# Turning exponentials and rows by DMA transposes instead of on TensorE, with longer input runs and scores further ahead

## The chip, the cores and the metric

One Trainium2 chip; the kernel runs on 8 of its cores, each with its own 512 of the 4096 output rows and no exchange between cores. The metric is the device time in microseconds of the slowest core.

## The reference

```python
# layer 0: x (4096, 512), adj (4096, 4096)
q = x @ Wq.T + bq; k = x @ Wk.T + bk; v = x @ Wv.T + bv
a = q @ k.T / sqrt(512) + adj + adj
x = layernorm(x + softmax(a, axis=-1) @ v)
# layer 1: 8 heads of 64
feats = einsum('nf,hfd->hnd', x, W)
dense = e_self[:, :, None] + e_neigh[:, None, :]     # products of feats with a_self, a_neigh
dense = where(dense >= 0, dense, 0.2 * dense) + -1e10 * (1 - adj)
out = einsum('hnm,hmd->hnd', softmax(dense, axis=-1), feats) + b
x = layernorm(x + relu(concatenated out))
```

## The kernel before

A core works on 8 tiles of 128 rows: four hold its own rows, and four hold, for each own row, the row of `x` at which that row's `adj` is largest, since the mask of -1e10 leaves only that neighbour in layer 1 (a proof sets a flag; a general path behind it covers other data). Operands of matmuls are split in a high and a low float16 part, and each product is three matmuls (high-high, high-low, low-high). A tile has 8 blocks of 512 keys. For each block TensorE makes the scores (12 matmuls of 512 columns), VectorE adds `adj`, ScalarE takes the exponential, TensorE turns the float32 exponentials in four 128x128 transposes into PSUM, ScalarE and VectorE split them, and TensorE multiplies them with the rows of `x` (12 matmuls, the values). TensorE's order is block by block: turn, values of the block before, scores of a block two tiles ahead less two blocks; small steps stand between them (`Tx`, `Ty`, `Tz`, `Tp` turn a tile's rows by TensorE, `Jq`, `Jv`, `Jf` are its products with weights). The first two tiles' scores run while the columns of `x` (`xT`) and `adj` come in; the rows of `x` (`xn`) come in after that.

Of the kernel before, what the change touches and what calls it, by code (L numbers as in the profile page):

```python
# [26 lines left out]
P = 128  # L27
# [4 lines left out]
def adj_resnorm_kernel(nc, x, x_t, x_own, x_own_t, adj, adj_own, wq, bq, wk, wv_t, bv, w1, b1, a_self, a_neigh, out):  # L32
# [11 lines left out]
    LAG = 2  # L44
    NY = 3
    WARM_UP = 17
# [10 lines left out]
    with ctx:  # L57
# [12 lines left out]
        def dram(name, shape, dt):  # L70
# [7 lines left out]
        y = sb("y", [P, NY, 2, KC, P], F16)  # L78
        mw = sb("m_w1", [P, 2, KC, D], F16)
# [46 lines left out]
        pT = spare[:, 0:2, :].bitcast(F16).rearrange("p s (a j q) -> p s a j q", a=2, j=JB)  # L126
# [11 lines left out]
        head_y = [row[:, 0:NY * P], rowT[:, :, :, :].rearrange("p a c q -> p (a c q)").bitcast(F32)[:, 0:NY * P]]  # L138
# [7 lines left out]
        S = [ps("S0"), ps("S1")]  # L146
        T = [ps("T0"), ps("T1")]
        O = [ps("O0"), ps("O1")]
# [25 lines left out]
        const_set, small_in, bq_in, bq_hi, bias_set = sems("const_set small_in bq_in bq_hi bias_set")  # L174
# [5 lines left out]
        xt_hi, xt_lo, xt_scaled, xt_lo_shared, xn_hi, xn_lo = sems("xt_hi xt_lo xt_scaled xt_lo_shared xn_hi xn_lo")  # L180
# [5 lines left out]
        a_ready, a_hi, a_lo, j_done, b_free = sems("a_ready a_hi a_lo j_done b_free")  # L186
# [3 lines left out]
        pt_done, p_hi, p_lo, pv_done = sems("pt_done p_hi p_lo pv_done")  # L190
# [12 lines left out]
        (g_m_in, g_w_in, g_x_in, g_turned, g_copied, g_feats_done, g_feats_set, g_en_done, g_en_set, g_en_out, g_en_in,  # L203
         g_adj_in, g_chain, g_logits, g_shift, g_exp, g_tr, g_pc, g_mm, g_o, g_res_in, g_res, g_mv, g_rstd, g_norm,
         g_stored) = [sem(f"general_{name}") for name in (
             "m_in", "weights_in", "x1_in", "x1_turned", "x1_copied", "feats_done", "feats_set", "e_done", "e_set",
             "e_out", "e_in", "adj_in", "chain", "logits", "shift", "exp", "turned", "copied", "multiplied", "heads_set",
             "residual_in", "result", "moments", "rstd", "normed", "stored")]
        HEADS = H * OWN

        def if_general(eng, path):

            eng.wait_ge(flag_set, 1)
            with eng.register("proven") as proven:
                eng.reg_load(proven, flag[0:1, 0:1])
                with eng.If_ne(proven, OWN * P):
                    eng.wait_ge(out_done, 16 * OWN)
                    path()
# [30 lines left out]
        def score_at(n, g, b, e):  # L249

            q = (n - b) * G + g - LAG
            return (b + 2 + q // G, q % G) if q >= 0 and b + 2 + q // G < e else None


        LAST_HEAD = {(PICKS, 6): "Hx", (PICKS, 7): "Jq", (PICKS + 1, 0): "Ty"}

        def small_steps(n, g, b, e):

            t, h = n - 1, n + 3
            tail = {}
            if b == 0 and t == LAST:
                tail = {1: "Lz", 2: "Jv", 3: "Nv", 6: "Nf"}
            elif t >= b:
                tail = {1: "Tz", 2: "Jv", 4: "Nv"}
                if winner(t):
                    tail[5] = "Tp"
                    if t < LAST - 1:  # L270
                        tail[6], tail[7] = "Jf", "Nf"
            steps = [(tail[g], t)] if g in tail else []
            if b == 0 and (n, g) == (MAIN, 4):
                steps.append(("Jf", LAST - 1))
            if h < e and h != LAST:
                first = 3 if n > b else 4
                head = {first: "Tx", first + 1: "Jq", first + 2: "Ty"}
                if g in head:
                    steps.append((head[g], h))
            if (n, g) in LAST_HEAD:  # L280
                steps.append((LAST_HEAD[n, g], LAST))
            return steps

        def first_steps(b):

            return [(s, b + k) for k in range(3) for s in ("Tx", "Jq", "Ty")]
# [3 lines left out]
        counted = {"T": 0, "J": 0, "N": 0, "H": 0, "L": 0}  # L290
        for b0, e0 in SEGMENTS:
            every = (first_steps(b0) if b0 else []) + [s for n0 in range(b0, e0 + 1) for g0 in range(G)
                                       for s in small_steps(n0, g0, b0, e0)]
            for s in every:
                at[s] = counted[s[0][0]]
                counted[s[0][0]] += 1
                products_before[s] = counted["J"]

# [16 lines left out]

        def columns(v):
# [3 lines left out]
        def keys_split(eng, count):  # L320

            eng.wait_ge(xt_lo, count)
            if count > XT_SHARED:
                eng.wait_ge(xt_lo_shared, count - XT_SHARED)

# [11 lines left out]
        def rows_free(eng, what, n):  # L337

            b = base(n)
            if what == "head":  # L340
                if n == NY:
                    eng.wait_ge(own_lo, NY)
                elif n >= b + 3:
                    eng.wait_ge(a_ready, at[("Tx", n - 1)] + 1)
            elif what == "tail":
                if n < 2:
                    eng.wait_ge(own_lo, n + 1)
                elif n < b + 2:
                    eng.wait_ge(a_ready, at[("Tx", n)] + 1)
# [28 lines left out]
        def _(sp):  # L378
            def load_rows(what, n):
# [7 lines left out]
                elif what == "head" and own(n):  # L387
                    dst = columns(dst)
                    src = x_own_t[:, t * P:(t + 1) * P].rearrange("(c p) q -> p c q", p=P)
# [6 lines left out]
            def load_adj(n, g):  # L396
                src, t = (adj_own, own_tile(n)) if own(n) else (adj, n - MAIN)
                if n >= base(n) + 2:
                    sp.wait_ge(pt_done, (n - 2) * G + g + 1)
                sp.dma_start(rows[:, n % 2, g * KB:(g + 1) * KB], src[t * P:(t + 1) * P, g * KB:(g + 1) * KB]  # L400
                             ).then_inc(adj_in[n % 2][g], 16)

            def load_xt(g):
                if g >= NXT:
                    keys_split(sp, g - NXT + 1)
                sp.dma_start(xt_stage[g % NXT], x_t[:, g * KB:(g + 1) * KB].rearrange("(c p) k -> p c k", p=P)  # L406
                             ).then_inc(xt_in[g % NXT], 16)

            def load_x(g):
# [4 lines left out]
                elif g > 3:  # L414
                    sp.wait_ge(xn_lo, g - 2)
                sp.dma_start(xn_stage[g], x[g * KB:(g + 1) * KB, :].rearrange("(j p) d -> p j d", p=P)
# [11 lines left out]

            def row_of(v):
                return v.rearrange("(a n) -> a n", a=1).broadcast_to([P, D])  # L430

            def tiles(b, e):
                for n in range(b, e + 1):
                    for g in range(G):
                        if n + 2 < e and not winner(n + 2):
                            load_adj(n + 2, g)
                        if g == 0 and n + 3 < e and not winner(n + 3) and n + 3 != LAST:
# [3 lines left out]
                        if g == 0 and n > b + 1 and winner(n - 2) and own_tile(n - 2) < OWN - 1:  # L441
                            store_out(n - 2)
                        if g == 1 and n > b and winner(n - 1) and own_tile(n - 1) < OWN - 1:
                            load_rows("x1", n - 1)
                        if g == 5 and n > b and not winner(n - 1):
# [3 lines left out]
                        if (n, g) == (0, 0):  # L449
                            sp.wait_ge(m_lo, KC)  # L450
                            sp.dma_start(m_d, mw[:, :, :, :].rearrange("p a c n -> p (a c n)")).then_inc(m_out, 16)
                            keys_split(sp, G)
# [5 lines left out]
                        if b == 0 and (n, g) in EARLY:  # L458
                            load_early(EARLY.index((n, g)))
# [27 lines left out]
            sp.dma_start(bqc[:, :], bq.rearrange("(c p) -> p c", p=P), allow_slow_non_contiguous=True).then_inc(bq_in, 16)  # L487
# [4 lines left out]
            sp.dma_start(bvb[:, :], row_of(bv)).then_inc(small_in, 16)  # L492
            sp.dma_start(b1b[:, :], row_of(b1)).then_inc(small_in, 16)
            sp.dma_start(an[:, :], a_neigh.rearrange("h d -> (h d)").rearrange("(p c) -> p c", c=KC)).then_inc(small_in, 16)
            for g in range(G):
                load_x(g)
            tiles(0, MAIN)
            store_out(LAST)
            sp.wait_ge(m_out, 16)
            for k in range(2):  # L500
                sp.wait_ge(x1_out[k], 16 * OWN // 2)
            sp.wait_ge(out_done, 16 * OWN)

            def general():
# [3 lines left out]
                for g in range(G):  # L508
                    load_adj(MAIN, g)
                    load_adj(MAIN + 1, g)  # L510
                tiles(MAIN, MAIN + NT)
# [11 lines left out]
                sp.dma_start(en_d, g_enT).then_inc(g_en_out, 16)  # L523
                sp.wait_ge(g_en_out, 16)
# [7 lines left out]
                for t in range(OWN):  # L532
                    if t:
                        sp.wait_ge(g_stored, 16 * t)
                    else:
                        sp.wait_ge(g_turned, NT + OWN)
                    sp.dma_start(xr[:, 0, :], x1_d[t * P:(t + 1) * P, :]).then_inc(g_res_in, 16)
                    sp.wait_ge(g_norm, t + 1)
                    sp.dma_start(out[t * P:(t + 1) * P, :], xr[:, 0, :]).then_inc(g_stored, 16)
                sp.wait_ge(g_stored, 16 * OWN)  # L540

            if_general(sp, general)
# [3 lines left out]
        def _(pool):  # L546
# [18 lines left out]
            def gather_adj(n, g):  # L565
                t = own_tile(n)
                pool.wait_ge(idx_set, t + 1)
                pool.wait_ge(pt_done, (n - 2) * G + g + 1)
# [42 lines left out]
            for g in range(G):  # L611
                pool.wait_ge(xn_hi, g + 1)
                pool.tensor_tensor(xn[:, JB * g:JB * (g + 1), 1, :], xn_stage[g], xn[:, JB * g:JB * (g + 1), 0, :],  # L613
                                   ALU.subtract).then_inc(xn_lo, 1)
                if g == G // 2:
# [15 lines left out]
        def _(pe):  # L631
# [8 lines left out]
            def score(n, g):  # L640
                i = score_order(n, g)
                if g == 0 and n >= NY:
                    pe.wait_ge(a_lo, at[("Ty", n)] + 1)
                if n < 2:
                    keys_split(pe, g + 1)
                if i >= 2:
                    pe.wait_ge(add_done, i - 1)
                split_product(S[i % 2][:, :], lambda a, c: y[:, n % NY, a, c, :], lambda b, c: xT[:, g, c, b, :],
                              head_y_lo if i == 0 else None).then_inc(s_done, 1)

            def transpose_exp(n, g):
                k = n * G + g
                pe.wait_ge(exp_done, k + 1)
                if k >= 2:
                    pe.wait_ge(p_lo, k - 1)
                for j in range(JB):
                    mm = pe.transpose(T[k % 2][:, j * P:(j + 1) * P], rows[:, n % 2, g * KB + j * P:g * KB + (j + 1) * P],  # L657
                                      ident[:, :])
                mm.then_inc(pt_done, 1)

            def first_score(b, m, g):

                if (m, g) == (1, G - 1):
                    transpose_exp(b, 0)
                score(b + m, g)

            def values(n, g):
                k = n * G + g
                pe.wait_ge(p_lo, k + 1)
                if n == 0:  # L670
                    pe.wait_ge(xn_lo, g + 1)
                if g == 0 and n >= 2:
                    pe.wait_ge(z_set, n - 1)
# [4 lines left out]
                mm.then_inc(pv_done, 1)  # L678

# [741 lines left out]
```

## Time and profile before

| what | before |
|---|---|
| time, median of 3 runs | 485.03 us (483.79 to 493.12) |
| span of the profiled execution, slowest core | 481.4 us (cores 475.7 to 481.4) |
| TensorE busy | 452.3 us, 94% |
| VectorE, ScalarE, GpSimd busy | 225.4, 160.2, 104.9 us |
| chain that ended last | TensorE 86%, DMA 5%, VectorE 3% |
| granted TensorE clock 24 to 84 us, and 132 to 460 us | 0.79 to 0.82, and 1.00 |
| DMA share 24 to 60 us, and 132 to 180 us | 0.98 to 1.01 (310 to 321 GB/s), and 0.29 |

A busy TensorE need not be at its peak, as the ends of matmuls are modelled. Shares are averages over stages with different limits: what ends last in a stage is read from the chain, the work followed back from the last instruction to what released it.

### The profile page before, as it was taken

How to read it: one execution, taken by the hardware profiler on the slowest of the kernel's cores; microseconds unless marked ns; L12 is line 12 of the kernel's file. 1: busy time of each engine (PE TensorE's matmuls, PEld its weight loads, DVE VectorE, ACT ScalarE, POOL GpSimd, SP SyncE). 2: the span in 40 equal slices, each digit the busy share in tenths (PEclk: the TensorE clock that was granted, in tenths of full speed). 3: DMA queues.
4: the chain of work that ended last, by engine and by line, in shares of the span. 5: the costliest groups of instructions: out<-in, count | busy, mean ns of one | idle time of the engine just before them, and what ended most of it. 6: DMA issues, size and time to landing. Idle time of an engine off the chain costs nothing.

```text
span 481.4 us, 6068 instructions; the slowest of 8 cores (475.7 to 481.4 us)
## 1 busy us (share of the span) xinstructions
PE 452.3 (94%) x2241; PEld 227.7 (47%) x2241; DVE 225.4 (47%) x510; ACT 160.2 (33%) x308; POOL 104.9 (22%) x95
## 2 busy tenths in 40 slices
PE   6699999975999999999999999999999999999991
PEld 4343444432454554554554554545454545555550
DVE  3469897438366545532534241543432333444432
ACT  4546446533152132312322231542131212434320
POOL 0003429673111213211222122122201010101101
PEclk9878888997999999999999999999999999999997
DMA  7999982990232232323121221311221111001001
GB/s 216 230 321 311 312 275 55 256 314 27 65 109 67 66 109 90 94 83 87 44 67 41 69 65 45 109 42 50 64 88 45 44 45 44 23 0 46 0 3 48
DMA packets 25125, 48.98 MB, mean 102 GB/s; under 512 B 2816, under 2 KB 4864, under 8 KB 24960
## 3 DMA queue, kind: packets, MB, share of 16 engines
q1 hardware_dynamic: 21888, 38.02, 26.2%
q0 software_dynamic: 3200, 10.49, 7.6%
q8 instruction: 20, 0.33, 0.3%
q14 instruction: 17, 0.14, 0.1%
HBM read 45.36 MB, written 3.15 MB: 101 GB/s over the span
## 4 chain that ended last, share of the span: by engine, by line
PE 86%; DMA 5%; DVE 3%; SPq 3%; issue 1%; ACT 0%; POOL 0%; POOLq 0%; DVEq 0%
PE S L637 35%; PE O L676 33%; PE B L637 8%; PE T L657 6%; DMA rows<-adj_own 5%; PE A L715 2%; PE T L781 1%; SPq L484 1%; SPq L394 1%; DVE top L1056 1%; SPq L406 0%; DVE cand L1037 0%; PE O L781 0%; PE A L781 0%; SPq L427 0%
## 5 line engine op out<-in xcount | busy, mean ns | idle before, releaser
L676 PE MATMUL O<-x_rows,spare 128*128 128x512 f16 x768 | 178.6, 383 | 8.8 <-DVE spare L1089 8.8
L637 PE MATMUL S<-x_cols,y 128*128 128x512 f16 x768 | 182.6, 393 | 0.6 <-DVE y L1311 0.5
L637 PEld LDWEIGHTS S<-x_cols,y 128*128 128x128 f16 x768 | 77.1, 101 | 98.1 <-issue 29.0
L676 PEld LDWEIGHTS O<-x_rows,spare 128*128 128x128 f16 x768 | 75.3, 99 | 87.9 <-DVE spare L1089 9.8
L1075 DVE CUSTOM_DVE_ANT_0 rows<-S,rows 128x512 f32<-128x512 f32 x64 | 44.2, 690 | 137.8 <-PE S L637 79.8
L841 ACT ACTIVATE spare<-T 128x512 f16<-128x512 f32 x64 | 38.0, 593 | 106.6 <-PE T L657 106.5
L569 POOL DMA_INDIRECT rows<-adj,pick x32 | 31.3, 978 | 160.3 <-PE T L657 152.5
L1089 DVE TENSOR_TENSOR spare<-T,spare 128x512 f16<-128x512 f32 x64 | 43.7, 683 | 38.0 <-ACT spare L841 37.6
L867 ACT ACTIVATE rows<-rows,nbias 128x512 f32<-128x512 f32 x64 | 45.8, 716 | 1.7 <-DVE nbias L1083 1.7
L657 PE MATMUL T<-ident,rows 128*128 128x128 f32 x256 | 38.6, 273 | 0.0
L657 PEld LDWEIGHTS T<-ident,rows 128*128 128x128 f32 x256 | 31.3, 141 | 8.2 <-issue 0.2
L613 POOL TENSOR_TENSOR x_rows<-x_rows 128x2048 f16<-128x2048 f32 x7 | 29.3, 4210 | 8.1 <-ACT x_rows L841 8.1
L841 ACT ACTIVATE x_rows<-x_rows 128x512 f16<-128x512 f32 (+2 forms) x18 | 21.5, 1198 | 25.3 <-DMA x_rows<-x 11.1
L586 POOL TENSOR_TENSOR ve<-mv,eps 128x1 f32<-128x1 f32 x12 | 2.3, 191 | 123.3 <-DVE mv L1109 102.6
L841 ACT ACTIVATE rowT<-A 128x512 f16<-128x512 f32 x15 | 8.9, 596 | 57.1 <-PE A L715 57.1
L637 PE MATMUL B<-m_w,rowT 128*128 128x512 f16 x96 | 22.0, 379 | 0.0
L1037 DVE MAX8 cand<-rows 128x8 f32<-128x512 f32 x24 | 15.8, 685 | 10.8 <-DMA rows<-adj_own 10.8
L637 PE MATMUL B<-wv,rowT 128*128 128x512 f16 x84 | 19.3, 379 | 0.0
L609 POOL TENSOR_TENSOR x_cols<-x_rows,x_cols 128x1024 f16<-128x1024 f32 x3 | 7.9, 2643 | 45.4 <-ACT x_rows L841 45.4
L1042 DVE FIND_INDEX8 cidx<-cand,rows 128x8 uint32<-128x512 f32 x24 | 16.2, 684 | 0.0
L841 ACT ACTIVATE row<-B 128x512 f32<-128x512 f32 x5 | 3.0, 597 | 39.0 <-PE B L637 39.0
L637 PEld LDWEIGHTS B<-m_w,rowT 128*128 128x128 f16 x96 | 9.4, 98 | 11.3
(151 smaller groups left out, 306.0 us busy)
## 6 DMA issues: line engine op xcount, KB each, us to landing
rows<-adj_own SPq DMA_DIRECT2D x32, 256.0 KB, 11.7
x_rows<-x SPq DMA_DIRECT2D x7, 1024.0 KB, 15.7
x_rows<-x_t SPq DMA_DIRECT2D x4, 1024.0 KB, 15.9
spare<-x_t SPq DMA_DIRECT2D x2, 1024.0 KB, 14.0
wv<-x_t SPq DMA_DIRECT2D x2, 1024.0 KB, 14.0
spare<-adj_own SPq DMA_DIRECT2D x8, 256.0 KB, 3.4
x_rows<-wq SPq DMA_DIRECT2D x4, 256.0 KB, 6.6
x_rows<-wk SPq DMA_DIRECT2D x4, 256.0 KB, 6.9
```

Of the source, the lines that this page charges most:

```text
L569: pool.indirect_dma_start(out=rows[:, n % 2, g * KB:(g + 1) * KB], out_offset=None, in_=adj.rearrange("n (g k) -> (n g) k", k=KB), in_offs ...
L613: pool.tensor_tensor(xn[:, JB * g:JB * (g + 1), 1, :], xn_stage[g], xn[:, JB * g:JB * (g + 1), 0, :], ALU.subtract).then_inc(xn_lo, 1)
L637: mm = pe.matmul(psum, sta(a, k), mov(b, k), start=(k + a + b == 0), stop=(k == KC - 1 and a == 1))
L657: mm = pe.transpose(T[k % 2][:, j * P:(j + 1) * P], rows[:, n % 2, g * KB + j * P:g * KB + (j + 1) * P], ident[:, :])
L676: mm = pe.matmul(O[n % 2][:, :], pT[:, k % 2, a, j, :], xn[:, g * JB + j, b, :], start=(g + j + a + b == 0), stop=(g == G - 1 and j == JB ...
L715: mm = pe.transpose(A[:, c * P:(c + 1) * P], src[:, c * P:(c + 1) * P], ident[:, :])
L841: return nc.scalar.activation(dst, src, ACT.Copy, scale=scale)
L867: nc.scalar.activation(piece, piece, ACT.Exp, bias=nbias[:, n % 2:n % 2 + 1], scale=2.0, accum_out=psums[:, n % 2, g:g + 1]).then_inc(exp_ ...
L1037: dve.max(cand[:, n % 2, g, :], scanned(n, g)).then_inc(cand_set, 1)
L1042: dve.max_index(cidx[:, n % 2, g, :], cand[:, n % 2, g, :], scanned(n, g)).then_inc(place_set, 1)
L1075: dve.tensor_tensor_reduce(out=piece, in0=S[i % 2][:, :], in1=piece, scale=1.0, scalar=-3.0e38, op0=ALU.add, op1=ALU.max, accum_out=pmax[: ...
L1089: dve.tensor_tensor(pT[:, k % 2, 1].rearrange("p j q -> p (j q)"), T[k % 2][:, :], pT[:, k % 2, 0].rearrange("p j q -> p (j q)"), ALU.subt ...
```

## The change

- Exponentials: ScalarE and VectorE split them before the turn, in rows in SBUF (`pr`, three slots), and one DMA transpose a block, issued by SyncE, turns both halves (128x1024 float16, 256 KB) into `pT`, three slots instead of two. The 64 groups of four TensorE transposes are gone.
- Rows (`Tx`, `Tz`, `Tp`) are split first and turned by a DMA transpose too; `Ty` is gone, since `Jq` makes the turned product directly, in 48 matmuls of 128 columns instead of 12 of 512. The last tile's attention rows (`Lz`) and, for the first three tiles, the head stay as they were.
- Scores have four PSUM banks instead of two, and stand two whole tiles ahead of the values, before them in each step.
- `WARM_UP` is 0 instead of 17 transposes. `x`, its transpose and `bq` come laid out by the host so that a partition reads 8 KB (2 KB for own rows) in one run. Half of the rows' blocks of `x` are loaded within the first tile's steps, and their low parts are split between VectorE and GpSimd.

```diff
-    WARM_UP = 17
+    NP = 3
+    WARM_UP = 0
...
-        pT = spare[:, 0:2, :].bitcast(F16).rearrange("p s (a j q) -> p s a j q", a=2, j=JB)
+        pT = [spare[:, s, :].bitcast(F16).rearrange("p (a j q) -> p a j q", a=2, j=JB) for s in range(2)] + [third]
...
-        S = [ps("S0"), ps("S1")]
         T = [ps("T0"), ps("T1")]
+        S = [ps("S0"), ps("S1")] + T
...
+            def turn_exp(k):
+
+                sp.wait_ge(p_lo, k + 1)
+                if k == 0:
+                    keys_split(sp, G)
+                elif k >= NP:
+                    sp.wait_ge(pv_done, k - NP + 1)
+                dst = pT[k % NP][:, :, :, :].rearrange("p a j q -> p (a j) q")
+                sp.dma_start_transpose(dst, pr[:, k % NP].rearrange("p a m -> p (a m)")).then_inc(p_turned[k % NP], 16)
+
+            def turn_row(step):
+
+                sp.wait_ge(row_lo, at[step] + 1)
+                if products_before[step]:
+                    sp.wait_ge(j_evicted, products_before[step])
+                sp.dma_start_transpose(rowT[:, :, :, :].rearrange("p a c q -> p (a c) q"),
+                                       row_halves.rearrange("p a d -> p (a d)")).then_inc(row_turned, 16)
...
-                sp.dma_start(xt_stage[g % NXT], x_t[:, g * KB:(g + 1) * KB].rearrange("(c p) k -> p c k", p=P)
+                sp.dma_start(xt_stage[g % NXT], x_t_blocks[g].rearrange("p (c k) -> p c k", c=KC)
...
             def values(n, g):
                 k = n * G + g
-                pe.wait_ge(p_lo, k + 1)
+                pe.wait_ge(*turned(k))
...
-                        mm = pe.matmul(O[n % 2][:, :], pT[:, k % 2, a, j, :], xn[:, g * JB + j, b, :],
+                        mm = pe.matmul(O[n % 2][:, :], pT[k % NP][:, a, j, :], xn[:, g * JB + j, b, :],
...
+                    if what == "Jq":
+                        for jc in range(KC):
+                            for c in range(KC):
+                                for a, b in ((0, 0), (0, 1), (1, 0)):
+                                    mm = pe.matmul(A[:, jc * P:(jc + 1) * P], mw[:, a, c, jc * P:(jc + 1) * P],
+                                                   rowT[:, b, c, :], start=(c + a + b == 0), stop=(c == KC - 1 and a == 1))
...
             def tiles(b, e):
                 for n in range(b, e + 1):
                     for g in range(G):
-                        if b * G < n * G + g < e * G:
-                            transpose_exp(n, g)
+                        block_of = score_at(n, g, b, e, 0)
+                        if block_of:
+                            score(*block_of)
                         if n * G + g > b * G and (n < e or g == 0):
                             values(*divmod(n * G + g - 1, G))
-                        block_of = score_at(n, g, b, e)
-                        if block_of:
-                            score(*block_of)
...
+            def exp_hi(k):
+                n, g = divmod(k, G)
+                act.wait_ge(exp_done, k + 1)
+                if k >= NP:
+                    act.wait_ge(*turned(k - NP))
+                scaled(pr[:, k % NP, 0], rows[:, n % 2, g * KB:(g + 1) * KB], 1.0).then_inc(p_hi, 1)
...
+            def exp_lo(k):
+                n, g = divmod(k, G)
                 dve.wait_ge(p_hi, k + 1)
+                dve.tensor_tensor(pr[:, k % NP, 1], rows[:, n % 2, g * KB:(g + 1) * KB], pr[:, k % NP, 0], ALU.subtract
+                                  ).then_inc(p_lo, 1)
```

## Rows read from the trace of the kernel before

**Rows 1.** The chain in order of time: start us, us, what (92 to 141 us).

```profile
92.19 15.22 DMA rows<-adj_own
110.14 3.22 DVE top L1056
...
133.04 2.59 PE O L676 x12
135.63 2.59 PE S L637 x12
138.65 2.59 PE O L676 x12
```

**Rows 2.** Groups of instructions, 132 to 440 us: busy us, mean ns | idle before.

```profile
L715 PE MATMUL A<-ident,row 128*128 128x128 f32 x48 | 7.2, 272 | 0.0
...
L637 PEld LDWEIGHTS B<-m_w,rowT 128*128 128x128 f16 x84 | 8.2, 98 | 9.9
```

**Rows 3.** The page's DMA issues: KB each, median us from issue to landing.

```profile
spare<-adj_own SPq DMA_DIRECT2D x8, 256.0 KB, 3.4
```

More of the change, by code:

```diff
@@ L29, with adj_resnorm_kernel @@
 LN2 = 0.6931471805599453
-def adj_resnorm_kernel(nc, x, x_t, x_own, x_own_t, adj, adj_own, wq, bq, wk, wv_t, bv, w1, b1, a_self, a_neigh, out):
+def adj_resnorm_kernel(nc, x, x_n_blocks, x_t_blocks, x_own, x_own_t_blocks, adj, adj_own, wq, bq, wk, wv_t, bv, w1, b1, a_self, a_neigh, out):
     N, D = x.shape
@@ L137, in adj_resnorm_kernel @@
             "p (a c n) -> p a c n", a=2, c=KC)
-        head_y = [row[:, 0:NY * P], rowT[:, :, :, :].rearrange("p a c q -> p (a c q)").bitcast(F32)[:, 0:NY * P]]
+        head_y = [row[:, 0:NY * P], y_rows[:, 0:NY * P]]
         W_AT = 3 * JB
@@ L189, in adj_resnorm_kernel @@
         s_done, add_done, nb_chain, nb_set, exp_done = sems("s_done add_done nb_chain nb_set exp_done")
-        pt_done, p_hi, p_lo, pv_done = sems("pt_done p_hi p_lo pv_done")
+        p_hi, p_lo, pv_done = sems("p_hi p_lo pv_done")
+        p_turned = [sem(f"p_turned{k}") for k in range(NP)]
         rs_set, rinv_set, z_set = sems("rs_set rinv_set z_set")
@@ L215, in if_general @@
                 eng.reg_load(proven, flag[0:1, 0:1])
+                if last is not None:
+                    last()
                 with eng.If_ne(proven, OWN * P):
@@ L266, in small_steps @@
             elif t >= b:
[L267 to L271, printed above, removed]
-            steps = [(tail[g], t)] if g in tail else []
+                tail = {1: "Tz", 3: "Jv", 5: "Nv"}
+            steps = [(tail[g], t)] if g in tail else []
+            if b == 0 and winner(t):
+                if g == 5:
+                    steps.append(("Tp", t))
+                if g == 7 and t < LAST - 1:
+                    steps.append(("Jf", t))
+            if b == 0 and g == 1 and winner(t - 1) and t - 1 < LAST - 1:
+                steps.append(("Nf", t - 1))
             if b == 0 and (n, g) == (MAIN, 4):
@@ L284, in first_steps @@
         def first_steps(b):
-            return [(s, b + k) for k in range(3) for s in ("Tx", "Jq", "Ty")]
+            return [(s, b + k) for k in range(3) for s in ("Tx", "Jq")]
         at = {}
@@ L324, in keys_split, with rows_split, row_is_turned, average_read @@
                 eng.wait_ge(xt_lo_shared, count - XT_SHARED)
+        def rows_split(eng, count):
+            eng.wait_ge(xn_lo, count)
+            eng.wait_ge(xn_lo_shared, count)
+        def row_is_turned(step):
+            return row_turned, 16 * (at[step] + 1)
+        def average_read(eng, n):
+            if n == LAST:
+                eng.wait_ge(z_set, 1)
+            else:
+                eng.wait_ge(row_lo, at[("Tz", n)] + 1)
         def rows_landed(eng, what, n):
@@ L432, in tiles @@
             def tiles(b, e):
+                for k in range(NP - 1):
+                    turn_exp(b * G + k)
                 for n in range(b, e + 1):
@@ L436, in tiles @@
                             load_adj(n + 2, g)
+                        if n * G + g + NP - 1 < e * G:
+                            turn_exp(n * G + g + NP - 1)
+                        for step in small_steps(n, g, b, e):
+                            if step[0][0] == "T":
+                                turn_row(step)
+                        if n == 0 and g < KC:
+                            load_x(KC + g)
+                        if (n, g) == (0, 4):
+                            load_small()
                         if g == 0 and n + 3 < e and not winner(n + 3) and n + 3 != LAST:
@@ L457, in tiles @@
                             load_weight(k + 2)
-                        if b == 0 and (n, g) in EARLY:
-                            load_early(EARLY.index((n, g)))
+                        if b == 0 and (n, g) == (1, 1):
+                            load_early(0)
+                        if b == 0 and (n, g) in EARLY[:G - 1]:
+                            load_early(EARLY.index((n, g)) + 1)
                         if b == 0 and (n, g) == (2, 4):
@@ L491, in _, with last_stores @@
                 load_adj(1, g)
[L492 to L495, printed above, removed]
+            for g in range(4):
                 load_x(g)
             tiles(0, MAIN)
[L498 to L502, printed above, removed]
+            def last_stores():
+                store_out(LAST)
+                sp.wait_ge(m_out, 16)
+                for k in range(2):
+                    sp.wait_ge(x1_out[k], 16 * OWN // 2)
+                sp.wait_ge(out_done, 16 * OWN)
             def general():
@@ L510, in general @@
                     load_adj(MAIN + 1, g)
+                for k in range(3):
+                    turn_row(("Tx", MAIN + k))
                 tiles(MAIN, MAIN + NT)
@@ L612, in _ @@
                 pool.wait_ge(xn_hi, g + 1)
-                pool.tensor_tensor(xn[:, JB * g:JB * (g + 1), 1, :], xn_stage[g], xn[:, JB * g:JB * (g + 1), 0, :],
-                                   ALU.subtract).then_inc(xn_lo, 1)
-                if g == G // 2:
+                for j in range(JB // 2, JB):
+                    ins = pool.tensor_tensor(xn[:, JB * g + j, 1, :], xn_stage[g][:, j, :], xn[:, JB * g + j, 0, :],
+                                             ALU.subtract)
+                ins.then_inc(xn_lo_shared, 1)
+                if g == 3:
                     gather_rows("head", PICKS)
@@ L649, in score @@
+                split_product(S[i % len(S)][:, :], lambda a, c: y[:, n % NY, a, c, :], lambda b, c: xT[:, g, c, b, :],
                               head_y_lo if i == 0 else None).then_inc(s_done, 1)
[L651 to L665, printed above, removed]
             def values(n, g):
                 k = n * G + g
-                pe.wait_ge(p_lo, k + 1)
+                pe.wait_ge(*turned(k))
                 if n == 0:
-                    pe.wait_ge(xn_lo, g + 1)
+                    rows_split(pe, g + 1)
                 if g == 0 and n >= 2:
-                    pe.wait_ge(z_set, n - 1)
+                    average_read(pe, n - 2)
@@ L696, in small @@
                 elif step == ("Jf", LAST - 1):
-                    split_product(S[0][:, :], lambda a, c: rowT[:, a, c, :], lambda b, c: mw[:, b, c, :]).then_inc(j_done, 1)
-                elif what[0] == "T":
-                    if i >= 1:
-                        pe.wait_ge(a_lo, i)
-                    if what == "Tx":
-                        k = fills[("head", n)][0]
-                        rows_landed(pe, "head", n)
-                        src = xr[:, k, :]
-                    elif what == "Ty":
-                        pe.wait_ge(b_free, at[("Jq", n)] + 1)
-                        src = row[:, :]
-                    elif what == "Tz":
-                        pe.wait_ge(z_set, n + 1)
-                        src = row[:, :]
-                    else:
-                        pe.wait_ge(x1_set, at[("Nv", n)] + 1)
-                        src = xr[:, n % 2, :]
-                    for c in range(KC):
-                        mm = pe.transpose(A[:, c * P:(c + 1) * P], src[:, c * P:(c + 1) * P], ident[:, :])
-                    mm.then_inc(a_ready, 1)
+                    last_winner(2)
+                    last_winner(3).then_inc(j_done, 1)
                 elif what[0] == "J":
@@ L728, in small @@
                         pe.wait_ge(ws_lo, 2 * KC)
-                    weight = wv if what == "Jv" else mw
-                    split_product(B[:, :], lambda a, c: rowT[:, a, c, :], lambda b, c: weight[:, b, c, :]
-                                  ).then_inc(j_done, 1)
+                    if what == "Jq":
+                        for jc in range(KC):
+                            for c in range(KC):
+                                for a, b in ((0, 0), (0, 1), (1, 0)):
+                                    mm = pe.matmul(A[:, jc * P:(jc + 1) * P], mw[:, a, c, jc * P:(jc + 1) * P],
+                                                   rowT[:, b, c, :], start=(c + a + b == 0), stop=(c == KC - 1 and a == 1))
+                        mm.then_inc(j_done, 1)
+                    else:
+                        weight = wv if what == "Jv" else mw
+                        split_product(B[:, :], lambda a, c: rowT[:, a, c, :], lambda b, c: weight[:, b, c, :]
+                                      ).then_inc(j_done, 1)
             def tiles(b, e):
@@ L785, in _ @@
             for m, g in first_scores:
-                first_score(0, m, g)
+                score(m, g)
             tiles(0, MAIN)
@@ L793, in general @@
                 for m, g in first_scores:
-                    first_score(MAIN, m, g)
+                    score(MAIN + m, g)
                 tiles(MAIN, MAIN + NT)
@@ L882, in attended @@
                 act.wait_ge(rinv_set, n + 1)
-                nc.scalar.activation(row[:, :], O[n % 2][:, :], ACT.Copy, scale=rinv[:, n % 2:n % 2 + 1]).then_inc(z_set, 1)
+                row_free(("Tz", n))
+                nc.scalar.activation(row_halves[:, 0, :], O[n % 2][:, :], ACT.Copy, scale=rinv[:, n % 2:n % 2 + 1]
+                                     ).then_inc(row_hi, 1)
             def attended_last():
@@ L941, in tiles @@
             def tiles(b, e):
-                for k in range(LAG):
+                for k in range(NP):
                     exponent(b, k)
+                    if k < NP - 1:
+                        exp_hi(b * G + k)
+                if b == 0:
+                    xn_high(1)
                 for n in range(b, e + 1):
@@ L947, in tiles @@
                             attended(n - 1)
-                        if n * G + g + LAG < e * G:
-                            exponent(*divmod(n * G + g + LAG, G))
-                        if n < e:
-                            exp_hi(n, g)
-                        if n == 0 and g < G // 2:
-                            xn_high(G // 2 + g)
+                        if n * G + g + NP < e * G:
+                            exponent(*divmod(n * G + g + NP, G))
+                        if n * G + g + NP - 1 < e * G:
+                            exp_hi(n * G + g + NP - 1)
+                        for step in small_steps(n, g, b, e):
+                            small(step)
+                        if n == 0 and g + 2 < G:
+                            xn_high(g + 2)
                         if b == 0 and weight_chunk(n, g) is not None:
                             weight(weight_chunk(n, g))
-                        for step in small_steps(n, g, b, e):
-                            small(step)
             for o in range(KC):
@@ L985, in _ @@
                 xt_high(g)
-            for g in range(G // 2):
-                xn_high(g)
+            xn_high(0)
             tiles(0, MAIN)
@@ L1121, in small @@
                 elif what[0] == "T":
-                    dve.wait_ge(a_hi, at[step] + 1)
-                    if what == "Ty":
-                        for c in range(KC):
-                            ins = dve.scalar_tensor_tensor(out=y[:, n % NY, 1, c, :], in0=A[:, c * P:(c + 1) * P],
-                                                           scalar=c8[:, c:c + 1], in1=y[:, n % NY, 0, c, :],
-                                                           op0=ALU.add, op1=ALU.subtract)
-                        ins.then_inc(a_lo, 1)
-                    else:
-                        lo_part(rowT[:, 1].rearrange("p c q -> p (c q)"), A[:, :], ROW_UP,
-                                rowT[:, 0].rearrange("p c q -> p (c q)")).then_inc(a_lo, 1)
+                    dve.wait_ge(row_hi, at[step] + 1)
+                    if what == "Tz":
+                        lo_part(row_halves[:, 1, :], O[n % 2][:, :], rinv[:, n % 2:n % 2 + 1], row_halves[:, 0, :]
+                                ).then_inc(row_lo, 1)
+                    else:
+                        src = rows_at if what == "Tp" else xr[:, fills[("head", n)][0], :]
+                        lo_part(row_halves[:, 1, :], src, ROW_UP, row_halves[:, 0, :]).then_inc(row_lo, 1)
+                elif what == "Jq":
+                    dve.wait_ge(y_full, queries.index(n) + 1)
+                    dve.tensor_tensor(y[:, n % NY, 1], columns(y_rows), y[:, n % NY, 0], ALU.subtract
+                                      ).then_inc(j_evicted, 1)
                 elif step == ("Jv", LAST):
@@ L1255, in tiles @@
                             find(g // 2)
+                        for step in small_steps(n, g, b, e):
+                            small(step)
+                        if n == 0 and g + 2 < G:
+                            xn_low(g + 2)
                         if b == 0 and weight_chunk(n, g) is not None:
                             weight_lo(weight_chunk(n, g))
-                        for step in small_steps(n, g, b, e):
-                            small(step)
                         if g == G - 1 and n < e:
@@ L1284, in _ @@
                         ).then_inc(own_lo, 1)
-            scan_pair(0, [largest])
             for ic in range(KC):
@@ L1314, in _ @@
             for i, (m, g) in enumerate(first_scores):
-                first_add(0, m, g)
+                if m == 1 and g >= G - 2:
+                    if g == G - 1:
+                        exp_lo(0)
+                        xn_low(0)
+                        exp_lo(1)
+                    largest(m, g)
+                    places(m, g)
+                add(m, g)
                 if m == 0 and g + 2 < G:
                     xt_low(g + 2)
-                if i % 2 and i // 2 + 1 < G:
+                if i % 2 and i // 2 + 1 < G - 1:
                     scan_pair(i // 2 + 1)
@@ L1396, with blocks @@
     R = x.shape[0] // CORES
+    def blocks(a):
+        return np.ascontiguousarray(a.transpose(0, 2, 1, 3).reshape(a.shape[0], 128, -1))
     same = {
         "x": x,
-        "x_t": np.ascontiguousarray(x.T),
+        "x_n_blocks": blocks(x.reshape(-1, 4, 128, 512)),
+        "x_t_blocks": blocks(x.T.reshape(4, 128, -1, 512).transpose(2, 0, 1, 3)),
         "adj": adj,
         "wq": np.ascontiguousarray(inputs["L0_gnn_Wq"]),
-        "bq": np.ascontiguousarray(inputs["L0_gnn_bq"]),
+        "bq": np.ascontiguousarray(np.asarray(inputs["L0_gnn_bq"]).reshape(4, 128).T),
         "wk": np.ascontiguousarray(inputs["L0_gnn_Wk"]),
```

219 lines of the change are left out of this document (119 added, 100 removed).

## The prediction

> From about 116 us on, the chain is TensorE alone: values and scores of 2.59 us each, block after block. Between the end of the scores at 138.22 and the values at 138.65 lie 0.43 us, the four transposes of a block [rows 1]. The change takes them out: 63 blocks at 0.43 us are 27 us, all on the path. The row transposes go as well; twelve groups from `row` hold 7.2 us in this stretch alone, and the six from `xr` about half as much, so some 9 us more [rows 2].
>
> Against that, `Jq` needs 48 weight loads instead of 12. At 98 ns each [rows 2] that is up to 4.7 us instead of 2.59, so up to 10 us for five of them; I take 8. In the stretch from 92 to 116 us the chain runs over a DMA (15.22 us) and the search for the largest (3.22 us) rather than over TensorE [rows 1]. More score banks, scores placed ahead of the values and longer input runs should win back about a quarter of that, say 5 us; I count nothing for the warm-up. Sum: 485 - 27 - 9 + 8 - 5 = 452 us.
>
> The turns must keep up. One moves 256 KB; a plain load of that size lands in 3.4 us on a quiet queue [rows 3]. Three slots allow a period of (landing + 2.59 + about 1) / 3, which is 2.3 us by that landing, below the 5.2 us of scores and values and also below the 2.59 us of the last two tiles, where no scores are left. The strongest way to the other side is that a transpose takes four times as long as the plain load, 13.6 us: the period is then 5.7 us, the blocks with scores lose their gain, and the 16 without lose about 43 us, which ends near 510 us.
>
> I predict 452 us, with a range of 436 to 475 us; the chances are 0.74 for faster by over 2%, 0.11 for within 2%, and 0.15 for slower by over 2%.

## The result, and the profile after

| what | before | after |
|---|---|---|
| time, median | 488.29 us of 4 runs (483.79 to 493.12) | 429.56 us of 4 runs (429.48 to 430.25) |
| ratio after to before | | 0.8866, 95% interval 0.8845 to 0.8887 |
| span of the profiled execution, slowest core | 481.4 us | 427.3 us (cores 420.0 to 427.3) |
| TensorE busy | 452.3 us, 94% | 401.5 us, 94% |
| DMA packets, bytes | 25125, 48.98 MB | 100484, 69.67 MB |

The kernel became 11.3% faster, about 55 us by the ratio; 452 us, some 33 us less, was forecast. The granted TensorE clock of some cores lies at 0.81 over a long stretch early in some executions, on core 0 of the profile before from 36 to 84 us; so the two traces are compared below on core 7 of the kernel before (480.3 us, full clock there) and core 5 of the changed one (427.3 us), and experiments also by the mean span of the cores whose mean clock is 0.96 or more ("cores at full clock": 478.3 us before, 26 cores of 13 runs on one chip; 424.7 us after, all 32 cores of 4 runs).

The chain of the changed kernel in order of time (start us, us, what) answers to the last lines of [rows 1]:

```profile
200.66 2.68 PE A L782 x48
203.34 2.59 PE T L711 x12
205.93 2.59 PE O L734 x12
208.52 2.59 PE T L711 x12
```

A step of scores (T and S are both score banks now) and values is 5.18 us; the 0.43 us of transposes between them are gone. L782 is the new `Jq`: 48 matmuls in 2.68 us. Its groups, with shapes kept apart, 108 to 265 us (busy us, mean ns | idle before), answer to [rows 2]:

```profile
L782 PE MATMUL A<-rowT,m_w 128*128 128x128 f16 x240 | 15.6, 230 | 3.8 <-DMA rowT<-row 3.8
...
L782 PEld LDWEIGHTS A<-rowT,m_w 128*128 128x128 f16 x240 | 15.1, 104 | 5.2 <-DMA rowT<-row 4.3
```

The 240 weight loads of five `Jq` still take about 100 ns each, as in [rows 2], but they overlap each other and the matmuls: 4.23 us for the first `Jq`, which ran after a wait at a granted clock of 0.50 and then 0.80, and 2.68 us for each of the others on the chain, not 48 times 98 ns.

The DMA issues of the changed kernel (KB each where given, median us from issue to landing) answer to [rows 3]:

```profile
spare<-adj_own SPq DMA_DIRECT2D x8, 256.0 KB, 4.3
...
spare<-p_rows SPq DMA_TRANSPOSE x43, 3.7
...
p_third<-p_rows SPq DMA_TRANSPOSE x21, 3.3
rowT<-row SPq DMA_TRANSPOSE x15, 3.2
```

A turn of 256 KB lands in 3.2 to 3.7 us by the median, as fast as the plain load of that size above it (4.3 us). The Trainium skill, in "Advanced Engine Details and Errata", section "X-Bar Transpose (TRN2)", says that transposing DMAs are as fast as regular ones; in landing time this trace agrees. Around 100 us it was not so quick, as the chain of the changed kernel shows:

```profile
98.76 5.58 SPq L444
104.39 6.43 DMA rowT<-row
```

From 96 to 108 us the DMA share was 1.25; issuing one turn kept SyncE's queue for 5.58 us, the turn of a row behind it landed 6.43 us after its issue began, and TensorE waited 3.8 us for it.

Stretches of core 7 of the kernel before, and then of core 5 of the changed one (stretch and length in us, busy us of each engine with its instructions, granted clock, DMA share, GB/s):

```profile
17.00:33.00 16.00, 10.39 (x71) 5.75 (x68) 9.51 (x18) 7.86 (x11) 0.00 (x0) 0.79 0.98 294
33.00:73.00 40.00, 39.22 (x180) 17.28 (x178) 38.31 (x83) 20.09 (x15) 11.96 (x6) 1.00 0.94 279
73.00:125.00 52.00, 37.62 (x163) 17.79 (x164) 24.49 (x55) 22.38 (x32) 32.26 (x9) 0.87 0.47 150
125.00:340.00 215.00, 215.00 (x1091) 109.61 (x1090) 92.14 (x224) 64.60 (x155) 43.20 (x48) 1.00 0.24 74
```

```profile
17.00:33.00 16.00, 15.40 (x112) 8.27 (x111) 14.41 (x24) 11.17 (x14) 0.00 (x0) 1.00 0.98 308
33.00:73.00 40.00, 40.00 (x187) 18.12 (x186) 39.59 (x83) 22.64 (x22) 13.44 (x8) 1.00 0.86 279
73.00:125.00 52.00, 45.79 (x241) 22.50 (x239) 42.27 (x80) 26.76 (x46) 26.21 (x17) 0.97 0.99 213
125.00:340.00 215.00, 215.00 (x1141) 103.31 (x1139) 92.40 (x231) 68.49 (x170) 51.70 (x54) 1.00 0.62 138
```

From 125 us on TensorE is full in both; there only work taken from it can shorten the time. Before 125 us it idled and its clock fell in the kernel before (0.79 and 0.87), and much less in the changed one (1.00 and 0.97). What TensorE waited for over the whole span, first on core 7 of the kernel before, then on core 5 of the changed one (us in total, times, longest):

```profile
PE T L657 <- ACT rows L867: 7.8, 1, 7.8
PE O L676 <- DVE spare L1089: 7.3, 4, 3.2
PE T L781 <- DVE m_w L1016: 5.1, 1, 5.1
```

```profile
PE A L818 <- DVE x_rows L1081: 7.0, 1, 7.0
PE A L782 <- DMA rowT<-row: 3.8, 1, 3.8
PE T L711 <- DVE pmax L1140: 1.9, 1, 1.9
```

The 7.0 us are the time before the first weights; before, a wait of 1.7 us and the warm-up of 3.9 us filled it up to the first product at 5.6 us. The other three waits of the kernel before, 20.2 us, all lie ahead of 125 us: ScalarE's first exponentials stood in its queue behind four blocks of rows of `x` (7.8), the values waited for split exponentials (7.3), and the head for low parts that stood in VectorE's queue behind searches of `adj` not yet landed (5.1). After such waits the granted clock was 0.50 for a while (the lower of its two levels, 1.2 GHz; from 80 to 83 us, for one), and three of the blocks there took 4.1 to 4.5 us by the timeline, where others took 2.75.

By the timeline, at 125 us the kernel before had done 20 score blocks and 5 value blocks, the changed one 25 and 8, and each one `Jq`: eight blocks of 2.59 us, 20.7 us ahead. From there the kernel before still had 58 groups of exponential transposes and 19 of rows, 77 at 0.435 us, 33.5 us. Together this is 54.2 us; the spans of these cores differ by 53.0 us.

### The profile page after: what moved, and what is told of

The parts are those of the page before. It is cut to its first block, busy times and chain, and to the rows that moved or that the text cites. A ratio compares the mean times of both kernels' runs of the same rounds, so it can differ in the third digit from the quotient of the medians.

```text
span 427.3 us, 5803 instructions; the slowest of 8 cores (420.0 to 427.3 us)
## 1 busy us (share of the span) xinstructions
PE 401.5 (94%) x2068; PEld 190.9 (45%) x2068; DVE 229.2 (54%) x511; ACT 159.8 (37%) x316; POOL 103.2 (24%) x103
## 2 busy tenths in 40 slices
DMA packets 100484, 69.67 MB, mean 163 GB/s; under 512 B 85856, under 2 KB 85856, under 8 KB 98272
## 3 DMA queue, kind: packets, MB, share of 16 engines
q1 hardware_dynamic: 97248, 58.74, 58.3%
## 4 chain that ended last, share of the span: by engine, by line
PE 64%; DVE 14%; DMA 10%; issue 5%; SPq 4%; ACT 2%; POOL 0%; DVEq 0%; POOLq 0%; ACTq 0%
PE O L734 29%; PE T L711 13%; PE S L711 12%; PE B L711 6%; DMA wv<-x_t_blocks 4%; PE A L782 3%; DMA rowT<-row 3%; DVE cidx L1107 2%; DVE rows L1140 2%; SPq L444 2%; DMA x_rows<-x_n_blocks 2%; DVE x_cols L1081 2%; DVE cand L1102 1%; DVE p_rows L1160 1%; DMA spare<-p_rows 1%
## 5 line engine op out<-in xcount | busy, mean ns | idle before, releaser
L734 PE MATMUL O<-x_rows,spare 128*128 128x512 f16 x516 | 117.9, 379 | 0.3 <-DMA spare<-p_rows 0.3
L711 PE MATMUL T<-x_cols,y 128*128 128x512 f16 x384 | 87.5, 379 | 1.9 <-DVE pmax L1140 1.9
L711 PE MATMUL S<-x_cols,y 128*128 128x512 f16 x384 | 87.5, 379 | 0.6 <-DVE y L1385 0.6
L734 PEld LDWEIGHTS O<-x_rows,spare 128*128 128x128 f16 x516 | 50.4, 98 | 61.2 <-DMA spare<-p_rows 0.8
L1160 DVE TENSOR_TENSOR p_rows<-rows,p_rows 128x512 f16<-128x512 f32 x64 | 49.5, 776 | 30.2 <-ACT p_rows L896 29.8
L734 PE MATMUL O<-x_rows,p_third 128*128 128x512 f16 x252 | 57.8, 379 | 0.5 <-DMA p_third<-p_rows 0.5
L711 PEld LDWEIGHTS T<-x_cols,y 128*128 128x128 f16 x384 | 37.3, 98 | 46.6 <-DVE pmax L1140 2.4
L711 PEld LDWEIGHTS S<-x_cols,y 128*128 128x128 f16 x384 | 37.4, 98 | 46.0 <-issue 0.9
L896 ACT ACTIVATE p_rows<-rows 128x512 f16<-128x512 f32 x64 | 40.2, 628 | 30.6 <-DMA spare<-p_rows 19.4
L734 PEld LDWEIGHTS O<-x_rows,p_third 128*128 128x128 f16 x252 | 24.5, 98 | 30.3 <-DMA p_third<-p_rows 1.0
```

Of the source, the lines that this page charges most:

```text
L711: mm = pe.matmul(psum, sta(a, k), mov(b, k), start=(k + a + b == 0), stop=(k == KC - 1 and a == 1))
L734: mm = pe.matmul(O[n % 2][:, :], pT[k % NP][:, a, j, :], xn[:, g * JB + j, b, :], start=(g + j + a + b == 0), stop=(g == G - 1 and j == JB ...
L896: return nc.scalar.activation(dst, src, ACT.Copy, scale=scale)
L1160: dve.tensor_tensor(pr[:, k % NP, 1], rows[:, n % 2, g * KB:(g + 1) * KB], pr[:, k % NP, 0], ALU.subtract).then_inc(p_lo, 1)
```

## The experiments

**The kernel before without TensorE's turns of exponentials** (no DMA in their place).

```diff
...
-                        if b * G < n * G + g < e * G:
-                            transpose_exp(n, g)
...
-                scaled(pT[:, k % 2, 0].rearrange("p j q -> p (j q)"), T[k % 2][:, :], 1.0).then_inc(p_hi, 1)
+                scaled(pT[:, k % 2, 0].rearrange("p j q -> p (j q)"), rows[:, n % 2, g * KB:(g + 1) * KB], 1.0).then_inc(p_hi, 1)
...
```

> The kernel before with one thing left out: TensorE no longer turns the exponentials, and ScalarE and VectorE split the unturned ones straight into the tile that the values read, so the averages are made from unturned exponentials and the output is not the reference's. No DMA turns are added, and the start stays as it was. Theory 1 (the 64 groups of transposes, 0.43 us each between scores and values, lie on the path from about 125 us to the end, and about five of them in the start, which waits for something else): 25 to 28 us less than before, about 457 to 460 us. Rival (most of the gain of the whole change comes from the order of the start, and the transposes partly fill time in which TensorE would wait for ScalarE or VectorE): at most 10 us less, 475 us or more.

Measured 469.33 us beside 493.87 us of the kernel before, ratio 0.9526 (0.9473 to 0.9579), 24.5 us less; cores at full clock 454.9 us (4 cores) beside 477.8 us (10), 22.9 us less. Its chain in order of time:

```profile
233.65 2.59 PE O L674 x12
236.24 2.59 PE S L637 x12
238.83 2.59 PE O L674 x12
241.42 2.59 PE S L637 x12
```

The step is 5.18 us here too, so from there on the transposes had lain on the path at their full price. The rival's 10 us is ruled out. The gain is a little under the 25 to 28 us expected.

**The changed kernel with the early searches put back in VectorE's queue.**

```diff
+            scan_pair(0, [largest])
             for ic in range(KC):
                 dve.wait_ge(m_hi, ic + 1)
...
-            scan_pair(0)
+            scan_pair(0, [places])
```

> The changed kernel with one part undone: the first two searches for the largest adj stand again ahead of the low parts of the product of the query and key weights in VectorE's queue. Theory 1 (in the kernel before TensorE sat idle for 5.1 us there, since VectorE's queue is in order and waited for adj, and then ran at half clock for some matmuls; the start is on the path): 4 to 7 us more than the changed kernel, 434 to 437 us. Rival (the values wait for the rows of x anyway, so that an earlier start is swallowed later): at most 1 us more, 429 to 431 us.

Measured 431.45 us; cores at full clock 424.7 us, as in the changed kernel. Its waits of TensorE, slowest core:

```profile
PE T L711 <- DVE pmax L1140: 2.9, 1, 2.9
PE T L836 <- DVE m_w L1081: 1.3, 1, 1.3
```

The wait for `m_w` came back with 1.3 us only. By the timeline the first scores began at 32.42 us instead of 28.83, and that was swallowed later: the rival held.

**The changed kernel with four blocks of rows of `x` ahead of ScalarE's first exponentials.**

```diff
...
-            xn_high(0)
+            for g in range(G // 2):
+                xn_high(g)
             tiles(0, MAIN)
```

> The changed kernel with one part undone: ScalarE takes the high parts of the first four blocks of the rows of x, and so waits for their loads, ahead of the first exponentials again, as before; loads and all else stay changed. Theory 1 (in the kernel before an undisturbed core's TensorE sat idle for 7.8 us behind this, and the four score banks do not cover it because VectorE's adds wait behind the first splits of exponentials): 4 to 8 us more than the changed kernel, 434 to 438 us. Rival (scores two tiles ahead fill the wait): at most 2 us more, under 432 us.

Measured 430.71 us; cores at full clock 425.6 us. The rival held: 0.9 us more on those cores.

**The changed kernel with scores after the values and two blocks later.**

```diff
-                        block_of = score_at(n, g, b, e, 0)
-                        if block_of:
-                            score(*block_of)
                         if n * G + g > b * G and (n < e or g == 0):
                             values(*divmod(n * G + g - 1, G))
+                        block_of = score_at(n, g, b, e, LAG)
+                        if block_of:
+                            score(*block_of)
```

> The changed kernel with one part undone on TensorE alone: in each step the values come first and then the scores, which stand two tiles less two blocks ahead, as before; the four banks stay. Theory 1 (the scores far ahead are what TensorE does at the start while the first values wait for exponentials, turns and rows of x): 3 to 8 us more than the changed kernel, 433 to 438 us. Rival (TensorE is kept busy without them, and the same scores are only done later): at most 1 us more, 429 to 431 us.

Measured 431.11 us; cores at full clock 426.8 us. Between the two: 1.5 us more by the median, 2.1 us on cores at full clock.

**The changed kernel with these three undone together, and the low parts of the rows of `x` on GpSimd alone.** The three diffs above and this one:

```diff
...
-                for j in range(JB // 2, JB):
-                    ins = pool.tensor_tensor(xn[:, JB * g + j, 1, :], xn_stage[g][:, j, :], xn[:, JB * g + j, 0, :],
-                                             ALU.subtract)
-                ins.then_inc(xn_lo_shared, 1)
+                pool.tensor_tensor(xn[:, JB * g:JB * (g + 1), 1, :], xn_stage[g], xn[:, JB * g:JB * (g + 1), 0, :],
+                                   ALU.subtract).then_inc(xn_lo_shared, 1)
...
```

> The changed kernel with four parts of its start undone together: the first searches ahead of the low parts of the weight product in VectorE's queue, the first four high parts of the rows of x ahead of the exponentials in ScalarE's queue, scores after values and two blocks later, and the low parts of the rows of x on GpSimd alone in one instruction a block. DMA turns, long runs, load order and no warm-up stay. The first three alone cost 1 to 2 us each. Theory 1 (the order of work in the start is worth about 17 us, and its parts stand in for one another, so that one alone shows little): 12 to 18 us more than the changed kernel, 442 to 448 us. Rival (that gain of the start comes from what stays here: the load order, the long runs, the missing warm-up): at most 5 us more, 435 us or less.

Cores at full clock took 436.0 us (18 cores), 11.3 us more than the changed kernel's 424.7 us; the medians, 465.09 beside 494.91 us of the kernel before, are not compared, since in each execution some cores were at about 0.92. TensorE's waits on core 7, a core at full clock:

```profile
PE O L731 <- DMA spare<-p_rows: 13.7, 4, 8.0
PE A L815 <- DVE x_rows L1077: 6.5, 1, 6.5
PE T L833 <- DVE m_w L1077: 0.7, 1, 0.7
```

The values now wait 13.7 us for the first turns, whose exponentials stand behind the rows of `x`. The rival's 5 us is passed clearly; the measured value is just under theory 1's 12 to 18. That the parts stand in for one another is not shown by it, as the low parts on GpSimd alone were not run by themselves, and the other three add up to 3.0 us on cores at full clock. VectorE's subtractions for the low parts of the exponentials, first on that core and then on core 5 of the changed kernel (ns, min/median/max):

```profile
L1156 DVE TENSOR_TENSOR p_rows<-rows,p_rows x64: 658/685/4542, 72.2 to 410.2; 128x512 f16<-128x512 f32 x64
L1160 DVE TENSOR_TENSOR p_rows<-rows,p_rows x64: 656/692/1641, 69.2 to 398.9; 128x512 f16<-128x512 f32 x64
```

The first two on that core took 4.0 and 4.5 us, while GpSimd subtracted whole blocks of the rows of `x` at about 4.1 us each; the first turn went out at 76.18 us, as the first of the two ended. In the changed kernel, where GpSimd takes half a block in two short pieces, none took more than 1.64 us on core 5.

**The changed kernel with the 17 start transposes, and then, on one other chip, that kernel and the changed kernel again.**

```diff
-    WARM_UP = 0
+    WARM_UP = 17
```

> The changed kernel with one part undone: 17 float32 transposes of the identity on TensorE at the start, as before. Theory 1 (the warm-up only lets the first matmuls run at full clock, and the granted clock of the rest is not set by it): mean granted clock 0.98 to 0.99 on most cores, 428 to 431 us. Rival (the warm-up brings on the lower granted clock that most cores of the kernel before show from about 33 us on): mean clock about 0.92 on most cores and 445 to 452 us.

> The changed kernel as it is, beside the two others on the same chip. Theory 1 (the 17 transposes at the start bring on the lower granted clock): cores at 0.98 to 0.99, 429 to 431 us. Rival (the lower clock belongs to the chip that ran it, since the kernel with four parts of the start undone and no transposes had it too): some cores at about 0.92 in most executions, 445 to 451 us.

> The changed kernel with the 17 transposes at the start, beside the changed kernel on the same chip. Theory 1: some cores at about 0.92 in nearly every execution, about 448 us, 17 to 20 us over the changed kernel. Rival: the same clocks and the same time as the changed kernel, within 2 us.

With the transposes 447.83 us, and 447.72 us in the second set; without them, beside the second set, 429.14 us (0.8657 of the kernel before there, 0.8575 to 0.8739), with one of four executions at 503.6 us. Cores of one execution of the second set with them (span, mean clock):

```profile
core 0: 419.6 us, clock 0.990
core 1: 422.2 us, clock 0.993
core 2: 445.7 us, clock 0.921
core 3: 445.1 us, clock 0.924
```

Of its cores 28 of 48 and then 18 of 48 were at about 0.92; of the changed kernel's, beside the second set, none of 32 (the four of one die in the 503.6 us were at 0.81). Cores at full clock took 422.7 us with the transposes and 423.8 us without: there their removal costs 1 us. The one execution with them in which all cores were at full clock took 427.13 us.

**The kernel before without them**, on that chip, the same edit.

> The kernel before with the 17 transposes at the start left out and nothing else. Theory 1: most cores at 0.96 to 0.98 instead of 0.92 to 0.93, and 480 to 486 us beside about 494 us of the kernel before. Rival: clocks and time of the kernel before, within 3 us.

Measured 497.52 us, ratio 0.9949 (0.9891 to 1.0008); cores at full clock 478.6 us beside 478.3 us. Cores at about 0.92 were 28 of 96, beside 70 of 104 of the kernel before; 8 more in each lay lower, at 0.81 to 0.88. The time followed the rival, the number of cores at 0.92 did not. What brings the low clock on stays open; the 54 us between cores at full clock do not come from it.

## Why the prediction was wrong

**Main cause of the gain: shown.** TensorE is full from 125 us until the last tile's tail, and the change takes its turning away. Without the transposes of exponentials alone, and with nothing in their place, the kernel before took 469.3 us beside 493.9 us, 24.5 us less (22.9 us on cores at full clock, those with a mean granted clock of 0.96 or more). The row transposes, 20 groups of about 0.435 us in the trace, add some 8.7 us; that part is read from the trace and was not run alone. The prediction took 27 us for the exponentials' transposes and 9 us for the rows'. The first was a little high, but its price of 0.43 us a block was right: a step of one block of scores and one of values fell from about 5.62 to 5.18 us. The 9 us came out near partly by luck: the two parts named for it, 7.2 us and about half as much, make 10.8, they are busy time of 0.6 us a group where the chain has 0.435, and they hold 18 of the 20 groups.

**The turns keep up: right.** The prediction took 3.4 us for the landing of a DMA turn, from a plain load of that size, and called 13.6 us the way to a slower kernel, near 510 us (its own terms, with the gain of the exponentials gone, are 485 - 9 + 8 - 5 + 43 and give 522). The turns landed in 3.2 to 3.7 us by the median, and after 125 us TensorE waited for them 0.3 us in all; before that it waited 3.8 us for the turn of a row and 0.5 us for one of exponentials.

**First failed step: the start, forecast at 5 us, gave about 18.** The prediction looked at 92 to 116 us alone and took a quarter of the chain's waits there, a DMA of 15.22 us and a search of 3.22 us. In the trace the changed kernel is eight blocks of 2.59 us ahead at 125 us, 20.7 us; seven groups of transposes gone by then are 3.0 us of it, and 17.7 us are the start. The kernel before idled 5.1 us ahead of the head's products, 7.8 us ahead of the first exponentials' turn and 7.3 us ahead of values, and its clock was 0.79 and 0.87 in the stretches around these waits. The first of them lies before the stretch that was looked at; the second does not show on the slowest core, the one profiled for the prediction, since that core ran at a granted clock of 0.81 from 36 to 84 us and was still busy with scores when an undisturbed one had run dry. With the early searches, the rows of `x` ahead of the exponentials, the later scores and the low parts on GpSimd alone put back together, cores at full clock took 436.0 us instead of 424.7 us: 11.3 us of the start are these four parts of the order of work together, shown (not side by side; in the later set on another chip the changed kernel was at 423.8 us, and the kernel before differed by up to 1.6 us between chips). The first three put back singly gave kernels of 431.45, 430.71 and 431.11 us beside 429.56 us, at most 2 us each. Whether the parts cover for one another or the fourth carries most of it stays open: it was not run alone, and with the four put back VectorE's subtractions for the exponentials, 0.69 us by the median, took up to 4.5 us beside GpSimd's. The remaining 6 us or so (load order, long runs and the rest) were not run apart; of the long runs the traces show little, as 294 and then 279 GB/s came in from 17 to 73 us before, and 308 and 279 GB/s after.

**Second failed step: `Jq`, forecast to cost 8 us, cost about 0.4.** The prediction multiplied 48 weight loads by their 98 ns. They do take that long, but overlap: 48 matmuls of 128 columns run in 2.68 us, 56 ns apart, beside 2.59 us for 12 of 512 columns; four such products on the full stretch cost 0.09 us more each (the fifth ran in the start, after a wait). The Trainium skill, in "TensorE: Matmul & The Clock Gate", section "Architectural detail: the array is 16× 32×32, not 1× 128×128", says that TensorE's queue can pull weight loads ahead of matmuls in flight; this trace agrees, with 4.7 us of loads inside 2.68 us.

**The warm-up (17 transposes at the start), counted as nothing: right at full clock, open for the slowest core.** Put back into the changed kernel, it made cores at full clock 1 us faster (422.7 beside 423.8 us); left out of the kernel before, it changed nothing there (478.6 beside 478.3 us). But the median time of the changed kernel with it was 447.7 us, inside the predicted range, and 429.1 us without, on one chip: with it 18 of 48 cores were at a mean clock of about 0.92, and without it none of 32. On one such core, of an earlier set on another chip, the granted clock was 0.81 from 12 to 165 us. The kernel before without it had fewer such cores too (28 of 96 beside 70 of 104) and was no faster (ratio 0.9949). What brings that clock on stays open, so whether removing the warm-up is worth nothing or up to 18 us to the slowest core does too.

So the turns were sized nearly right, and the start and `Jq` were off by about 13 and 8 us in the same direction. That is nearly all of the 22 us between the 452 us forecast and the 429.56 us measured, and put the time below the range of 436 to 475 us.

## What to carry to other kernels

On a full engine, price what leaves it by its step in the chain (0.43 us a block here) and multiply; on an engine that waits, add up its waits over all of the start, on a core at full clock, since a lower clock hides them. Parts of a reordering can show next to nothing when undone singly (at most 2 us each for three of them here) and much more together (11.3 us for four), so undo them together before calling them worthless, and each alone before saying which one it was. Price many small matmuls by the chain's duration of such a group, and not by the sum of their weight loads.

## What the runs showed of the hardware that had not been expected

- A DMA turn lands as fast as a plain load (3.2 to 3.7 beside 4.3 us by the median), but keeps the DMA engines busy for longer: from 125 to 340 us the share rose from 0.24 at 74 GB/s to 0.62 at 138 GB/s, so the added 64 GB/s took 0.38 and the first 74 only 0.24, about 1.8 times as much a byte. Over the whole span an estimate from the DMA queue q1 of the page gives the same: 38.02 MB in 26.2% of 481.4 us before, 58.74 MB in 58.3% of 427.3 us after, and the 20.7 MB more are the 79 turns of 256 KB. Packets of under 512 B were 85856 instead of 2816, which puts them down to the turns.
- Issuing one turn kept SyncE's queue for 1.22 us (median of both destinations; 5.58 us at the longest), beside 0.4 to 0.7 us for most of the plain loads on the chain at the start.
- Weight loads of 98 ns each run 56 ns apart, in the 48 matmuls of `Jq` in 2.68 us.
- Kernels with 17 float32 transposes at the start had more cores at a mean clock of about 0.92 than the same kernels without, on one chip: 18 of 48 beside none of 32, and 70 of 104 beside 28 of 96; 0, 4, 8 and 8 more lay at 0.81 to 0.88. Cores at 0.92 occur with and without them (18 of 40 in the changed kernel with the four parts put back, which has none), so the cause is open.
- Some VectorE instructions that begin while a long GpSimd subtraction runs end only about when it ends. A copy of 128x2, 0.17 us at its shortest in the kernel before, took 3.22 us from 110.14 us on, while GpSimd of the same core was busy as follows:

```profile
109.26 4.07 POOL L613 TENSOR_TENSOR x_rows<-wv,x_rows 128x2048 f16<-128x2048 f32 x1 [2.08 <-ACT x_rows L841]
```

  So most of the 3.22 us that the prediction called the search for the largest was this copy standing beside GpSimd. In the changed kernel, whose pieces on GpSimd are shorter, the longest such copy on core 5 took 0.80 us.
